# Moving W_down's absolute sums from the FFN to out_proj in a Mamba-2 block with a ternary FFN

### What does this kernel compute?

```python
x = x + mamba2(layernorm(x))                 # ends in  yn @ out_proj_w
x = x + ffn(layernorm(x))

def ternary_quant(w):
    scale = mean(abs(w)) + 1e-8              # one mean over the whole matrix
    return clip(round(w / scale), -1, 1) * scale

def ffn(x):                                  # d_model 2048, d_expert 8192
    hidden = silu(x @ ternary_quant(W_up).T) * (x @ ternary_quant(W_gate).T)
    return hidden @ ternary_quant(W_down).T
```

### What was edited?

- The 128 W_down jobs stand in out_proj, in 40 portions of three or four behind ScalarE's small steps of token tiles 0 to 13, with four buffers; a job issues the load of the job three further on. Two of the buffers lie where FFN input tiles 6 and 7 are written later. The sum is reduced at the end of out_proj, and the scale follows at unit 4 instead of 60.
- out_proj takes the second half of the tokens first (rows 1024 to 2047) and spills their FFN input; tiles 8 to 15 of the loop are the first half and stay in SBUF.
- The FFN input is stored by token tile, so a moving operand of 512 columns consists of four runs of 128, and a spilled tile is one 4 KB run a partition.
- The last token tile belongs to the first half now. Unit 0 does its first 512 tokens, waits for that tile, transposes it, and then does the other 512.

```diff
@@ -104,7 +104,7 @@
         self.tab_s = scr("tab_s", (8, 128, 3, 128), F32)
         self.ynT_s = scr("ynT_s", (16, 128, 32, 128), BF16)
         self.x1_s = scr("x1_s", (T, DM), F32)
-        self.x2T_s = scr("x2T_s", (128, 16, 1024), BF16)
+        self.x2T_s = scr("x2T_s", (128, 8, 16, 128), BF16)
 
         self.c_expa = self.vf(145.75, NH)
         self.sums = self.sb("abs_sums", 256, F32)
@@ -191,7 +191,7 @@
         self.s_jl = [s(f"job_landed{i}") for i in range(3)]
         self.s_job = s("job_done")
         self.s_wow = [s(f"wo_written{i}") for i in range(3)]
-        self.s_jd = [s("down_job_landed0"), s("down_job_landed1")]
+        self.s_jd = [s(f"down_job_landed{i}") for i in range(4)]
         self.s_djob = s("down_job_done")
         self.s_red = s("sums_reduced")
         self.s_sum = s("sums_broadcast")
@@ -982,26 +982,36 @@
 
     def xT(self):
 
-        return self.vb(128, 16384).rearrange("p (k c) -> p k c", k=16)
+        return self.vb(128, 16384).rearrange("p (t k c) -> p t k c", t=8, k=16)
 
     def x2_stage(self, tt):
-        return self.vb(196 + 4 * (tt % 2), 2048).rearrange("p (k c) -> p k c", k=16)
+        return self.xT()[:, tt % 2]
 
     def x2_dst(self, tt):
-        if tt < 8:
-            return self.xT()[:, :, tt * 128:(tt + 1) * 128]
-        return self.x2_stage(tt)
+        return self.x2_stage(tt) if tt < 8 else self.xT()[:, tt - 8]
+
+    def tok(self, dram, tt):
+
+        r = (tt + 8) % 16 * 128
+        return dram[r:r + 128, :]
+
+    def wait_x2_free(self, e, tt):
+        if tt >= 8:
+            for i in range(2):
+                e.wait_ge(self.s_x2w[i], 16 * 4)
+        elif tt >= 2:
+            e.wait_ge(self.s_x2w[tt % 2], 16 * (tt // 2))
 
     def sp_out(self, e):
         for tt in range(16):
             if tt >= 2:
                 e.wait_ge(self.s_omm, 4 * (tt - 1))
             e.dma_start(out=self.yn_buf(tt).rearrange("p (s b) -> p s b", s=32),
-                        in_=self.ynT_s[tt]).then_inc(self.s_yn[tt % 2], 16)
+                        in_=self.ynT_s[(tt + 8) % 16]).then_inc(self.s_yn[tt % 2], 16)
             if tt >= 2:
                 e.wait_ge(self.s_x1w[tt % 2], 16 * (tt // 2))
                 e.wait_ge(self.s_oxl, tt - 1)
-            e.dma_start(out=self.xr_buf(tt), in_=self.x_in[tt * 128:(tt + 1) * 128, :]
+            e.dma_start(out=self.xr_buf(tt), in_=self.tok(self.x_in, tt)
                         ).then_inc(self.s_xr[tt % 2], 16)
 
     def gram(self, tt):
@@ -1090,18 +1100,20 @@
             e.tensor_scalar(self.xl2(), xb, st[:, 32:33], st[:, 34:35],
                             ALU.subtract, ALU.mult).then_inc(self.s_oxl, 1)
         self.quantise(e, 1)
+        self.dve_ln2_evict(e, 15, [self.pb[2].bitcast(BF16)])
+        e.wait_ge(self.s_djob, 128)
+        e.tensor_reduce(st[:, 42:43], self.sums[:, 0:128], axis=AX.X, op=ALU.add
+                        ).then_inc(self.s_red, 1)
 
     def dve_ln2_evict(self, e, tt, banks):
         e.wait_ge(self.s_otr, 2 * tt + 1)
-        if tt >= 10:
-            e.wait_ge(self.s_x2w[tt % 2], 16 * (tt // 2 - 4))
+        self.wait_x2_free(e, tt)
         e.tensor_copy(self.x2_dst(tt)[:, 0:8, :], banks[0].rearrange("p (k c) -> p k c", c=128)
                       ).then_inc(self.s_oevV, 1)
 
     def act_ln2_evict(self, e, tt, banks):
         e.wait_ge(self.s_otr, 2 * tt + 2)
-        if tt >= 10:
-            e.wait_ge(self.s_x2w[tt % 2], 16 * (tt // 2 - 4))
+        self.wait_x2_free(e, tt)
         e.activation(self.x2_dst(tt)[:, 8:16, :], banks[1].rearrange("p (k c) -> p k c", c=128),
                      AF.Copy).then_inc(self.s_oevA, 1)
 
@@ -1134,8 +1146,16 @@
             if tt:
                 e.wait_ge(self.s_oadd, 4 * tt)
             e.activation(st[:, 38:39], st[:, 37:38], AF.Exp, scale=-0.5).then_inc(self.s_rms, 1)
+            if tt == 0:
+                e.wait_ge(self.s_red, 2)
+                for i in range(4):
+                    self.load_down_job(e, i)
+            elif tt < 14:
+                self.act_down_jobs(e, 3 * tt - 2)
             if tt:
                 self.act_ln2_evict(e, tt - 1, self.pt)
+            if 0 < tt < 14:
+                self.act_down_jobs(e, 3 * tt - 1)
             e.wait_ge(self.s_ost, 5 * tt + 5)
             e.activation(st[:, 35:36], st[:, 33:34], AF.Ln, bias=self.c["eps128"][:, 1:2]
                          ).then_inc(self.s_rstd, 1)
@@ -1143,19 +1163,22 @@
             if tt:
                 e.wait_ge(self.s_oxl, tt)
             e.activation(st[:, 34:35], st[:, 35:36], AF.Exp, scale=-0.5).then_inc(self.s_rstd, 1)
+            if tt < 14:
+                self.act_down_jobs(e, 3 * tt)
+        self.act_ln2_evict(e, 15, [None, self.pb[3].bitcast(BF16)])
 
     def pool_out(self, e):
         for tt in range(16):
             e.wait_ge(self.s_oadd, 4 * tt + 4)
-            e.dma_start(out=self.x1_s[tt * 128:(tt + 1) * 128, :], in_=self.xr_buf(tt)
+            e.dma_start(out=self.tok(self.x1_s, tt), in_=self.xr_buf(tt)
                         ).then_inc(self.s_x1w[tt % 2], 16)
-            if tt >= 9:
+            if 1 <= tt <= 8:
                 self.pool_spill(e, tt - 1)
 
     def pool_spill(self, e, tt):
         e.wait_ge(self.s_oevV, tt + 1)
         e.wait_ge(self.s_oevA, tt + 1)
-        e.dma_start(out=self.x2T_s[:, :, (tt - 8) * 128:(tt - 7) * 128], in_=self.x2_stage(tt)
+        e.dma_start(out=self.x2T_s[:, tt], in_=self.x2_stage(tt)
                     ).then_inc(self.s_x2w[tt % 2], 16)
 
 
@@ -1220,8 +1243,6 @@
         for t in range(192):
             e.wait_ge(self.s_q, t + 1)
             e.dma_start(out=self.tern_s[t], in_=self.ring(t)).then_inc(self.s_tw[t % 4], 16)
-            if t == 3:
-                self.pool_spill(e, 15)
             if t == 132:
                 self.wait_used(e, 63)
                 for i in range(2):
@@ -1234,6 +1255,29 @@
             e.wait_ge(self.s_q, t + 1)
         else:
             e.wait_ge(self.s_tr2[t % 4], 16 * (t // 4 + 1))
+
+    def pe_unit0(self, e):
+
+        e.wait_ge(self.s_oadd, 60)
+        e.wait_ge(self.s_gex, 16)
+        e.wait_ge(self.s_oevV, 15)
+        e.wait_ge(self.s_oevA, 15)
+        for blk in range(2):
+            if blk:
+                e.wait_ge(self.s_oadd, 64)
+                self.pe_ln2_transpose(e, 15, [self.pb[2].bitcast(BF16), self.pb[3].bitcast(BF16)])
+                e.wait_ge(self.s_oevV, 16)
+                e.wait_ge(self.s_oevA, 16)
+            for part in range(2):
+                self.wait_tiles(e, 0, part)
+                for k in range(16):
+                    mm = e.matmul(self.pb[4 + 2 * part + blk],
+                                  self.ring(part)[:, k * 128:(k + 1) * 128],
+                                  self.xT()[:, 4 * blk:4 * blk + 4, k, :],
+                                  start=(k == 0), stop=(k == 15))
+                if blk and part == 0:
+                    mm.then_inc(self.s_umm, 1)
+        mm.then_inc(self.s_wused, 1)
 
     def pe_ffn(self, e):
         for half in range(2):
@@ -1245,33 +1289,24 @@
                 elif half:
                     e.wait_ge(self.s_dnev, 28 + 4 * n)
                 elif n == 0:
-                    e.wait_ge(self.s_oadd, 60)
-                    e.wait_ge(self.s_gex, 16)
-                    e.wait_ge(self.s_oevV, 15)
-                    e.wait_ge(self.s_oevA, 15)
-                else:
-                    e.wait_ge(self.s_oadd, 64)
-                    self.pe_ln2_transpose(e, 15, [self.pb[2].bitcast(BF16),
-                                                  self.pb[3].bitcast(BF16)])
+                    self.pe_unit0(e)
+                    continue
                 if half and n == 0:
                     e.wait_ge(self.s_x2r, 16)
-                if half == 0 and n == 60:
+                if half == 0 and n == 4:
                     e.wait_ge(self.s_red, 3)
                     e.matmul(self.pb[b + 2][:, 0:1], self.c["ones_f"], self.st2[:, 42:43],
                              start=True, stop=True).then_inc(self.s_sum, 1)
                 for part in range(2):
                     t = 2 * n + part
-                    if half == 0 and n == 60 and part:
+                    if half == 0 and n == 4 and part:
                         e.wait_ge(self.s_scal, 2)
                     self.wait_tiles(e, half, t)
-                    if half == 0 and n == 1 and part:
-                        e.wait_ge(self.s_oevV, 16)
-                        e.wait_ge(self.s_oevA, 16)
                     for k in range(16):
                         for blk in range(2):
                             mm = e.matmul(self.pb[b + 2 * part + blk],
                                           self.ring(t)[:, k * 128:(k + 1) * 128],
-                                          self.xT()[:, k, blk * 512:(blk + 1) * 512],
+                                          self.xT()[:, 4 * blk:4 * blk + 4, k, :],
                                           start=(k == 0), stop=(k == 15))
```

(42 more changed lines are left out.)

### Where does the old version spend its time?

One profiled execution on the slowest core, in us unless ns is written; L12 is line 12 of the kernel. 1 busy time (PEld: TensorE's weight loads), 2 busy tenths in 40 slices (PEclk: granted clock), 3 DMA queues, 4 the chain that ended last, 5 costly groups with the idle time before them and its releaser, 6 DMA issues.

```text
span 5372.5 us, 66781 instructions; the slowest of 8 cores (5318.3 to 5372.5 us)
## 1 busy us (share of the span) xinstructions
PE 4762.1 (89%) x24284; PEld 2242.3 (42%) x24284; DVE 2110.4 (39%) x2572; ACT 1495.1 (28%) x2232; POOL 640.7 (12%) x670
## 2 busy tenths in 40 slices
PE   2699889889977769999988888798889999999999
PEld 2344444444433335554433333343334444444444
DVE  5356556556654422225545444454441000000000
ACT  1467667667655510001222222100000000000000
POOL 0032332332321210001000000010000000000000
PEclk9899999999998889999999999899999999999999
DMA  6475775765766562337777777777763222222333
GB/s 178 119 171 138 170 169 145 172 158 147 173 161 158 155 211 102 119 114 231 257 255 258 251 260 240 246 255 228 230 213 101 77 79 79 71 79 79 106 107 118
DMA packets 255634, 883.91 MB, mean 165 GB/s; under 512 B 37840, under 2 KB 58832, under 8 KB 222416
## 3 DMA queue, kind: packets, MB, share of 16 engines
q1 hardware_dynamic: 113328, 408.47, 25.0%
q10 hardware_dynamic: 99072, 303.11, 19.4%
q0 software_dynamic: 42912, 168.05, 10.4%
HBM read 747.14 MB, written 174.59 MB: 172 GB/s over the span
## 4 chain that ended last, share of the span: by engine, by line
PE 53%; DMA 29%; ACT 5%; DVE 5%; issue 4%; ACTq 2%; SPq 1%; POOLq 1%; DVEq 0%; POOL 0%
DMA arena<-wd 18%; PE pb L1272 18%; PE pb L1291 14%; PE pb L578 9%; PE pb L1014 8%; DMA arena<-wo 5%; DVE arena L691 3%; DMA out<-arena 2%; DMA arena<-wg 1%; DMA arena<-wu 1%; ACT L869 1%; ACT arena L835 1%; PE pb L604 1%; ACT arena L869 1%; PE pb L608 1%
## 5 line engine op out<-in xcount | busy, mean ns | idle before, releaser
L1272 PE MATMUL pb<-arena 128*128 128x512 bf16 x8192 | 1808.5, 384 | 134.9 <-DVE arena L1216 134.4
L1272 PEld LDWEIGHTS pb<-arena 128*128 128x128 bf16 x8192 | 808.0, 99 | 1134.3 <-issue 195.5
L578 PE MATMUL pb<-arena 128*128 128x512 bf16 x5120 | 1194.6, 390 | 32.2 <-ACT arena L835 25.4
L1291 PE MATMUL pb<-arena 128*128 128x512 bf16 x4096 | 902.5, 383 | 46.3 <-DVE arena L1326 29.9
L578 PEld LDWEIGHTS pb<-arena 128*128 128x128 bf16 x5120 | 514.3, 101 | 666.5 <-issue 111.6
L691 DVE SCALAR_TENSOR_TENSOR arena<-arena,c_convw 128x512 f32<-128x512 bf16 (+2 forms) x576 | 526.9, 915 | 303.0 <-ACT arena L837 260.3
L1308 DVE TENSOR_TENSOR arena<-arena,pb 128x1024 bf16<-128x1024 bf16 x128 | 156.3, 1221 | 1224.3 <-PE pb L1272 818.3
L1291 PEld LDWEIGHTS pb<-arena 128*128 128x128 bf16 x4096 | 402.9, 99 | 545.6 <-issue 73.7
L1364 ACT ACTIVATE arena<-pb,c_scal 128x1024 bf16<-128x1024 f32 x128 | 141.5, 1106 | 1406.2 <-PE pb L1272 868.9
L1014 PE MATMUL pb<-arena 128*128 128x512 bf16 x2048 | 480.9, 382 | 24.8 <-DMA arena<-ynT_s 18.5
L1216 DVE SCALAR_TENSOR_TENSOR arena<-arena,c_scal 128x2048 bf16<-128x2048 f32 x192 | 451.6, 2352 | 20.0
(11 more groups left out here) (110 smaller groups left out, 2933.6 us busy)
## 6 DMA issues: line engine op xcount, KB each, us to landing
tern_s<-arena POOLq DMA_DIRECT2D x192, 512.0 KB, 8.8
arena<-tern_s SPq DMA_DIRECT2D x192, 512.0 KB, 4.2
arena<-wu ACTq DMA_DIRECT2D x128, 512.0 KB, 4.6
arena<-wg ACTq DMA_DIRECT2D x128, 512.0 KB, 4.7
arena<-wu SPq DMA_DIRECT2D x64, 1024.0 KB, 7.8
arena<-wg SPq DMA_DIRECT2D x64, 1024.0 KB, 9.0
arena<-wd ACTq DMA_DIRECT2D x128, 512.0 KB, 7.1
arena<-wd SPq DMA_DIRECT2D x64, 1024.0 KB, 7.2
```

Source lines behind the costliest of these rows:

```text
L578: mm = e.matmul(self.pb[n % 3], w[:, k * 128:(k + 1) * 128], self.xlnT()[:, k, tb * 512:(tb + 1) * 512], start=(k == 0), stop=(k == 15))
L1272: mm = e.matmul(self.pb[b + 2 * part + blk], self.ring(t)[:, k * 128:(k + 1) * 128], self.xT()[:, k, blk * 512:(blk + 1) * 512], start=(k ...
L1291: mm = e.matmul(self.pb[tt], self.h(8 * g8 + es)[:, tt * 128:(tt + 1) * 128], self.ring(2 * m + es // 4)[:, (es % 4) * 512:(es % 4 + 1) * ...
```

### How fast was the old version?

| | |
|---|---|
| time, median of 3 runs | 5382.03 us (5373.41 to 5858.33) |
| profiled execution | 5374.03 us, span 5372.5 us on the slowest core |
| spans of the eight cores | 5318.3 to 5372.5 us |
| TensorE busy | 4762.1 us (89%) |
| VectorE, ScalarE busy | 2110.4 us (39%), 1495.1 us (28%) |
| DMA | 883.91 MB, mean 165 GB/s; 37,840 packets under 512 B |
| mean granted TensorE clock | 0.957 |
| ScalarE's W_down jobs (L1352) | 128, 135.2 us busy, 746.7 us idle just before them, behind the load of wd |

### What was predicted before the run?

ScalarE's in-order wait for W_down jobs with one load in flight was taken to stall TensorE in the first half's units. 200 - 20 - 10 - 10 = 160 us gained gave 5222 us, range 5190 to 5275.

### Did it help?

Change in run time: -3.4%.

The changed kernel took 5211.46 us (median of four runs, 5191.07 to 5866.26); the kernel before, with a fourth run beside it, 5395.90. The ratio is 0.966, 95% interval 0.959 to 0.973, so 3.4% faster. The forecast was 5222. In some executions one half of the chip (four cores) ran at a lowered clock and took longer; the medians just given include them, and all ratios and comparisons leave them out. The profiled execution took 5221.41 us, span 5219.9 on core 3.

A forecast was written before the change was run, and what follows sets the result against it.

The forecast's parts named there:

- The 200 us at stake: First half's up/gate units: the stage takes 1077 us, 64 units at TensorE's pace 877; the difference could be won back.
- The 20 us that were left for stalls and clock: First half's up/gate units: 20 us of the 200 were expected to stay lost to stalls and clock.
- 10 us were put down for the first of the 64 units: Unit 0 of the first half: needing the last token tile now was estimated to cost 10 us.
- For out_proj 10 us were put down: out_proj: 67 MB more, 282 GB/s in all, would make loads slow; 10 us allowed.
- that room: out_proj: four loads in flight, TensorE up to four banks ahead and longer spill rows would keep the cost to 10 us.
- less than 296 seen: First half's units: without the jobs about 230 GB/s remain, less than the 296 that the unstalled stretch carried.
- The other side: out_proj: loads still arriving one after another, 7.5 us a job, would add some 600 us, about 5800 us; slower 0.03.

### Why was the prediction right, and what it credited wrongly?

**The main cause.** Before, the first half's up/gate units were held back by ScalarE, which worked through the W_down jobs with one 0.5 MB load in flight. A job's Abs waited for its load, and as the engine takes its instructions in order, the next SiLU waited behind it, then VectorE's product, then the quantisation of the next weight tile, then TensorE. 107 jobs in 800 us are 7.5 us a job; 128 jobs over 56 units are 2.3 a unit, so 17 us a unit, where TensorE's work is 13.8. That the depth of the loads is the cause, and not the place or the bytes, is shown by one run: with four buffers, a job issuing the load of the job three further on, and the jobs left where they were, the stage fell from 1058 to 894 us (mean of the cores), as far as with the whole change (896), and the time by the same 3.3% (ratio 0.967, the whole change 0.966). The Trainium skill ("TensorE: Matmul & The Clock Gate", section "Architectural detail: the array is 16× 32×32, not 1× 128×128") says that ScalarE's queue is strictly first in, first out; the trace before agrees: SiLU starts at 3110.87, right behind a job that waited 10.36 us.

**The 200 us at stake.** The prediction set the stage's 1077 us on the slowest core against 877, 64 units at TensorE's pace. That step held: the stage after is 897 us on the slowest core and 895 to 898 on all, so 180 of the 200 came back. The 20 us that were left for stalls and clock in the ordinary units were hardly needed: no unit but the first waits, and the other 63 take 13.8 us instead of 13.7, 7 us in all; the rest of what did not come back, 13 us, is the first unit. The 120 us of waits in 800 us that the prediction went by were not all that TensorE lost in the kernel before. Over the whole stage it was idle for 152 of 1077 us; one wait of 17.1 us stood before unit 60, for the sum of the jobs themselves:

```profile
3472.68 0.56 PE L1260 MATMUL pb<-ln_stats,c_ones_f 128*128 128x1 f32 x2 [17.14 <-DVE ln_stats L1314]
```

After the change it was idle for 9 of 897 us. That is 143 of the 180 us. The other 37 are the same matmuls done faster: TensorE was busy for 925 us of the stage before and 888 after. They go with the granted clock, 0.93 in the mean of the stage before, so partly at the lower of its two levels (1.2 GHz), where TensorE kept stopping; after the change it is 0.99 over the stage and 1.00, the upper level (2.4 GHz), in the 750 us behind the first units.

**Unit 0 and out_proj.** 10 us were put down for the first of the 64 units, unit 0, which now needs the last token tile. It took 26.8 us, 13 more than the plain unit that the prediction's 877 us count for it, and 4.4 more than unit 0 of the kernel before (22.4). The reason given was the smaller part: 1.5 us of waiting went to the last token tile, 7.4 to the second weight tile. For out_proj 10 us were put down; it became 2 us shorter. ScalarE still waited 111 us for loads there, and TensorE stayed busy for 380 of 380 us. Of the reasons that the prediction gave for that room the runs show one, the depth of the loads: with one load in flight in out_proj the stage grew by 205 us, and the kernel took 5416 us, about 0.8% more than before the change. The depth was not four, as the prediction has it, but three once the jobs run, since a job issues the load of the job three further on. The four banks that TensorE can run ahead are not shown to matter, since no run changes them.

**How the sum came out.** 20, 10 and 10 us were taken off the 200, which left 160; 7, 13 and -2 were measured, which leaves 182. The runs that compare went from a median of 5382.0 to 5201.5 us, 180.5 less, so the allowances were too large by some 20 us, and the forecast of 5222 lay above. The two profiled executions are only 153 us apart, since Mamba ended 26 us later on the slowest core after; no part of the prediction bears on that.

**What was credited wrongly.** The prediction named the load in flight as what held the units, but then took the gain from moving the jobs' bytes out: the units would run free since what remains needs only 230 GB/s, less than 296 seen. That sum was not needed, and 296 was no limit. With the jobs in place and four buffers the units moved 315 GB/s, the DMA engines were 96% busy, VectorE waited 225 of 600 us for weight tiles, and TensorE was busy for 597.6 of them. Moving the jobs does free the units, with one load in flight too (896 us), but then out_proj pays more than they gain; with four buffers the move buys nothing that the buffers alone do not. With only the jobs put back, in the old form, and the reversed halves and the split unit 0 kept, the units took 1063 us again. So the forecast came out since the change has the depth in it, and its time alone could not tell the depth from the place.

**The other side.** The prediction's way to be slower was that loads still come one after another, which it priced at 600 us more in out_proj. The mechanism exists, as the run with one load in flight shows, but the price was 205 us: the prediction took the 7.5 us a job of the busy units, and in out_proj a job came every 5.0 us, with a lone load landing in 4.4.

**The spill.** The longer rows of the spill (the second half's FFN input, stored to DRAM) were counted in its favour. No run shows a gain in time from them. With only the jobs put back, so with the long rows and an out_proj without the jobs' loads, a spill landed in 7.8 us; with the short rows of the kernel before in 7.7. In the changed kernel it took 14.1, in a stage with two and a half times the traffic, and with one load in flight there 3.0, so its landing went with what else was under way. What did change with the rows is GpSimd's instruction that issues a spill, 0.53 us instead of 1.15; it ends no wait of TensorE in out_proj. The count of 37,840 packets under 512 B, the same before and after, says nothing of the rows: in 800 us of the units before, without any spill, there were 4,689 of them for 295 DMA issues, about 16 an issue.

### What carries over to other kernels?

Before a background job is moved out of a busy stage, ask how many of its loads are in flight: a load that is issued only when its predecessor has landed is alone in flight, however many buffers there are, and on an engine that works in order the wait is passed to whatever stands behind. The row to look for is a large wait of a side engine for a DMA whose count times its landing time fills the stage (here 107 loads of 7.1 us in 800 us), even if the engine is busy only a fifth of the time. More loads in flight cost two buffers and a few lines here and gave the whole gain; a new place without them made the kernel about 0.8% slower. Whether two loads in flight would have been enough was not run. What the new place has over the old one is room: the DMA is busy 73% of the time in the units, where with the jobs in place it is busy 96%. The engine that the waits name beside TensorE (here VectorE) may itself be waiting for a third one, so follow the timeline of one stalled unit back to the first DMA.

### What was unexpected of the hardware?

- With the jobs in place and four buffers, a core's DMA held 315 GB/s over 600 us with all eight cores at work, 0.96 of its engines' time, and 1 MB weight loads landed in 9.1 to 9.6 us (6.0 and 8.1 in the kernel after, at 229 GB/s). The Trainium skill ("DMA: Bandwidth & Descriptors", under Specifications) gives about 358 GB/s as a core's share of HBM; over stretches of hundreds of us the traces stay below it, single slices of 9.5 us in the changed out_proj show up to 391 GB/s of DMA traffic, and no run shows the limit itself.
- The same 0.5 MB load on ScalarE's queue landed, with one in flight, in 4.4 us in an out_proj that moved 180 GB/s and in 7.1 us in units that moved 254; with four buffers in 7.5 us at 286 GB/s and 8.5 at 315. Here landing time went with the stage's traffic, and a price per load taken from one stage did not hold in another.
- A moving operand of four runs of 128 columns, 4 KB apart, showed no cost, as was forecast: in 600 us of the second half's units, where TensorE never waits, it did 2782 matmuls after and 2781 before, 379 ns mean in both.
